# Score maxima of a windowed attention layer: 32-row strip products replaced by 128-row products of spread queries, and a new order of the unit ends

### Which function is being tuned?

```python
B, SQ, SKV, D, H = (2, 256, 256, 128, 16)
W = D // H                                  # 8 per head
...
q = _heads(x_q @ Wq.T + bq)                 # here 1024 queries, 16 heads
k = _heads(x_k @ Wk.T + bk)                 # here 6404 keys
v = _heads(x_v @ Wv.T + bv)
scores = jnp.einsum('bhqw,bhkw->bhqk', q, k) / np.sqrt(W).astype(np.float32)
m = mask[:, None, None, :].astype(scores.dtype)
scores = scores - 10000.0 * (1.0 - m)
p = jax.nn.softmax(scores, axis=-1)
h = jnp.einsum('bhqk,bhkw->bhqw', p, v)
...
x = x + _L0_xattn_ref(_layernorm(x, axis=-1), ctx_1024, ctx_1024, mask_BxS2_ik0, ...)
```

### What was edited?

- Before, a product of maxima contracted over the 32 partitions of one head (`strip(j)` of queries and keys). Now VectorE writes, for each group of four heads, four copies of the queries, each with the partitions of the other three heads set to zero (`wqz`, three groups at a time; the fourth is written when the first has been used). The product then contracts over all 128 partitions, with the same 416 columns.
- The ring's order is a list, read by both engines. The first 3 maxima of the unit after next come ahead of the transposition of the maxima, 13 more right behind it and 6 more ahead of the transposition of the accumulator of the unit that ended. The scores that open a unit are issued in the ordinary place, ahead of the values of the last tile.
- ScalarE copies the accumulator behind the first tile's exponentials of the next unit.
- Some waits of VectorE on its own steps go.

```diff
-UEVENTS = 43
+LEAD = 16
+SETTLE = 3
+QZ = 3
...
+        wqz = arena[:, qz_at:qz_at + QZ * 4 * SQ // 2].bitcast(F16).rearrange("p (g j n) -> p g j n", g=QZ, j=4)
+        assert QZ * 4 <= H - QUADS
...
-        wq_ready = sem("wq_ready")
+        wqz_ready = sem("wqz_ready")
...
+        ring, of_unit, t_event = [], [], {}
...
+
+        def add_max(n, at, upto):
+
+            while at < upto:
+                banks = min(1 if len(ring) % 2 else 2, UBANKS - at)
+                ring.append(("max", n, at, banks))
+                at += banks
+            return at
+
+        def add_lead(n, at):
+
+            if n + 1 < UNITS:
+                at = add_max(n + 1, 0, SETTLE)
+            t_event[n] = len(ring)
+            ring.append(("maxT", n, 0, 1))
+            return add_max(n + 1, at, LEAD) if n + 1 < UNITS else 0
+
+        add_max(0, 0, UBANKS)
+        led = add_lead(0, 0)
+        of_unit.append(len(ring))
+        for n in range(UNITS):
+            if n:
+                led = add_max(n + 1, led, led + 6) if n + 1 < UNITS else 0
+                ring.append(("accT", n - 1, 0, 1))
+            if n + 1 < UNITS:
+                add_max(n + 1, led, UBANKS)
+                led = add_lead(n + 1, 0)
+            of_unit.append(len(ring))
+        ring.append(("accT", UNITS - 1, 0, 1))
...
-                    act.wait_ge(wpv, WT * (n + 1))
-                    nc.scalar.copy(wacc[:, n % 2, :], T4[:, 3, :]).then_inc(wacc_copied, 1)
+                        if t == 0 and n:
+                            act.wait_ge(wpv, WT * n)
+                            nc.scalar.copy(wacc[:, (n - 1) % 2, :], T4[:, 3, :]).then_inc(wacc_copied, 1)
+                act.wait_ge(wpv, WT * UNITS)
+                nc.scalar.copy(wacc[:, (UNITS - 1) % 2, :], T4[:, 3, :]).then_inc(wacc_copied, 1)
...
-                def max_group(n, e, at, banks):
+                def fill(e):
+
+                    kind, n, at, banks = ring[e]
                     if e >= 2:
                         pe.wait_ge(ring_free, e - 1)
-                    for i in range(at, at + banks):
-                        qt, kc, j = i // 16, i // 4 % 4, i % 4
-                        q = 4 * (n % 2) + qt
-                        last = nc.tensor.matmul(T4[:, ring_bank(e) + i - at, 0:WCK],
-                                                qs[strip(j), n // 2, P * q:P * (q + 1)],
-                                                wks[strip(j), n // 2, WCK * kc:WCK * (kc + 1)], start=True, stop=True)
-                    last.then_inc(ring_full, 1)
...
+                    b = ring_bank(e)
+                    if kind == "max":
+                        pe.wait_ge(wqz_ready, n // 2 + 1)
+                        for i in range(at, at + banks):
+                            qt, kc, j = i // 16, i // 4 % 4, i % 4
+                            q = 4 * (n % 2) + qt
+                            last = nc.tensor.matmul(T4[:, b + i - at, 0:WCK], wqz[:, n // 2 % QZ, j, P * q:P * (q + 1)],
+                                                    wks[:, n // 2, WCK * kc:WCK * (kc + 1)], start=True, stop=True)
+                    elif kind == "maxT":
+                        pe.wait_ge(wmaxsel_ready, n + 1)
+                        for t in range(4):
+                            last = nc.tensor.transpose(T4[:, b, P * t:P * (t + 1)], wmaxsel[:, t, :], ident)
+                    else:
+                        pe.wait_ge(wacc_copied, n + 1)
+                        for t in range(4):
+                            last = nc.tensor.transpose(T4[:, b, P * t:P * (t + 1)], wacc[:, n % 2, P * t:P * (t + 1)],
+                                                       ident)
                     last.then_inc(ring_full, 1)
...
-                        pe.wait_ge(wq_ready, n + 1)
+                        pe.wait_ge(ring_free, t_event[n] + 1)
...
-                for e, at, banks in max_events(0):
-                    max_group(0, e, at, banks)
-                max_transposes(0)
+                for e in range(of_unit[0]):
+                    fill(e)
                 wscore(0)
                 for n in range(UNITS):
+                    first, count = of_unit[n], of_unit[n + 1] - of_unit[n]
+                    steps = WT if n + 2 < UNITS else WT - 3
                     for t in range(WT):
-                        if t < WT - 1:
+                        if WT * n + t + 1 < WT * UNITS:
                             wscore(WT * n + t + 1)
-                        if n < UNITS - 1:
-                            for e, at, banks in max_events(n + 1)[UEVENTS * t // WT:UEVENTS * (t + 1) // WT]:
-                                max_group(n + 1, e, at, banks)
+                        for e in range(first + count * min(t, steps) // steps, first + count * min(t + 1, steps) // steps):
+                            fill(e)
                         wvalues(WT * n + t)
-                    if n < UNITS - 1:
-                        max_transposes(n + 1)
-                        wscore(WT * (n + 1))
-                    acc_transposes(n)
+                fill(len(ring) - 1)
...
+                def spread(g):
+
+                    for j in range(4):
+                        last = nc.vector.tensor_scalar(wqz[:, g % QZ, j, :], qs[:, g, :], rowsel(j), None, ALU.mult)
+                    last.then_inc(wqz_ready, 1)
+
+                def drain(e):
+
+                    kind, n, at, banks = ring[e]
+                    b = ring_bank(e)
+                    dve.wait_ge(ring_full, e + 1)
+                    if kind == "max":
+                        if at + banks == UBANKS:
+                            dve.wait_ge(ring_free, e + 1)
+                            step(nc.vector.tensor_reduce(wm16.rearrange("p (t j) -> p t j", j=4),
+                                                         wmp[:, n % 2, :].rearrange("p (t k j) -> p t j k", k=WC, j=4),
+                                                         AX.X, ALU.max))
+                            nc.vector.tensor_scalar(wmaxsel[:, :, MAX_ROW::32],
+                                                    wm16.rearrange("p (t j) -> p t j", j=4), -1.0 / SCORE, SHIFT0,
+                                                    ALU.mult, ALU.add).then_inc(wmaxsel_ready, 1)
+                            if n % 2 and n // 2 + QZ < QUADS:
+                                spread(n // 2 + QZ)
+                    elif kind == "maxT":
+                        q = qs[:, n // 2, (n % 2) * 512:(n % 2 + 1) * 512]
+                        nc.vector.tensor_tensor(q, T4[:, b, :], q, ALU.add).then_inc(ring_free, 1)
+                    else:
+                        dve.wait_ge(ring_free, e)
+                        o = T4[:, b, :].rearrange("p (t j w) -> p t j w", t=4, j=4)
+                        step(nc.vector.tensor_scalar(wrec.rearrange("p (t j) -> p t j", j=4), o[:, :, :, W0], SA, None,
+                                                     ALU.mult))
+                        step(nc.vector.reciprocal(wrec, wrec))
+                        h = h0[:, 4 * (n % 2):4 * (n % 2) + 4, 32 * (n // 2):32 * (n // 2 + 1)].rearrange(
+                            "p t (j w) -> p t j w", w=W0)
+                        nc.vector.tensor_tensor(h, o[:, :, :, 0:W0],
+                                                wrec.rearrange("p (t j) -> p t j", j=4).unsqueeze(3)
+                                                .to_broadcast([P, 4, 4, W0]), ALU.mult).then_inc(ring_free, 1)
+
+                for g in range(QZ):
+                    spread(g)
+                for e in range(len(ring)):
+                    drain(e)
+                dve.wait_ge(ring_free, len(ring))
...
```

### What did one profiled run look like?

The page is one execution under the profiler, slowest core; times in us unless marked ns, Lnnn a source line. Parts: engine busy times, 40 slices in busy tenths (PEclk is TensorE's granted clock), DMA queues, the critical chain, the costliest instruction groups (busy, mean ns, idle before and its releaser), DMA issues.

```text
span 2342.5 us, 63251 instructions
## 1 busy us (share of the span) xinstructions
PE 1973.9 (84%) x28767; PEld 1096.4 (47%) x28767; DVE 1880.9 (80%) x1967; ACT 1611.5 (69%) x1610; POOL 44.8 (2%) x25
## 2 busy tenths in 40 slices
PE   1567777777557599999999999999999999999986
PEld 0221111111134356666666666666666666666664
DVE  6875655555478788898999899899899899889975
ACT  2324444444424388888888888888888888889980
POOL 0300000000210000000000000000000000000000
PEclk9755655566779799999999999999999999999997
DMA  4000000000101000000000000000000000000000
GB/s 141 0 0 0 1 1 1 1 0 1 61 10 48 2 2 2 3 2 3 2 3 2 3 2 2 2 2 2 3 3 3 2 2 3 2 3 2 3 2 9
DMA packets 8436, 19.77 MB, mean 8 GB/s; under 512 B 1250, under 2 KB 5892, under 8 KB 7916
## 3 DMA queue, kind: packets, MB, share of 16 engines
q1 hardware_dynamic: 7480, 11.53, 1.7%
q10 hardware_dynamic: 692, 4.24, 0.5%
HBM read 15.24 MB, written 0.52 MB: 7 GB/s over the span
## 4 chain that ended last, share of the span: by engine, by line
PE 53%; ACT 20%; DVE 18%; issue 7%; DMA 1%; DVEq 1%; SPq 0%; ACTq 0%
PE S L1141 17%; PE A L929 7%; ACT probs L766 6%; ACT arena L766 6%; DVE probs L1369 5%; PE A L1158 4%; PE A L882 4%; PE A L1162 4%; PE A L1160 4%; ACT arena L764 3%; ACT arena L769 2%; PE S L916 2%; DVE xhat L1685 2%; PE A L800 1%; PE A L1075 1%
## 5 line engine op out<-in xcount | busy, mean ns | idle before, releaser
L1141 PE MATMUL S<-arena 64*128 64x512 f16 x4896 | 633.1, 378 | 50.0 <-ACT arena L766 13.8
L1682 DVE SCALAR_TENSOR_TENSOR arena<-arena 128x2048 f16<-128x2048 f32 x204 | 467.5, 2292 | 95.1 <-ACT arena L769 95.1
L1158 PEld LDWEIGHTS A<-arena 128*128 128x128 bf16 x4896 | 444.8, 98 | 98.6 <-issue 70.2
L1158 PE MATMUL A<-arena 128*128 128x65 f16 x4896 | 478.5, 193 | 6.0 <-DVE xhat L1685 4.6
L1160 PE MATMUL A<-arena 128*128 128x64 f16 x4896 | 476.7, 192 | 0.0
L1160 PEld LDWEIGHTS A<-arena 128*128 128x128 bf16 x4896 | 447.6, 98 | 5.9
L764 ACT ACTIVATE arena<-S 128x1024 f32<-128x1024 f32 x408 | 396.1, 1024 | 25.5 <-PE S L1141 15.1
L769 ACT ACTIVATE arena<-arena 128x2048 f32<-128x2048 f32 x204 | 390.2, 1913 | 6.5
L1369 DVE TENSOR_REDUCE probs<-A 128x1 f32<-128x416 f32 (+1 forms) x344 | 259.9, 798 | 152.3 <-PE A L882 142.6
L619 ACT ACTIVATE arena<-S 128x1024 f32<-128x1024 f32 x208 | 200.1, 1022 | 227.5 <-PE S L916 227.5
L1141 PEld LDWEIGHTS S<-arena 64*128 64x128 f16 x4896 | 190.7, 94 | 327.0 <-ACT probs L766 74.3
(11 more groups left out here) (232 smaller groups left out, 2511.1 us busy)
## 6 DMA issues: line engine op xcount, KB each, us to landing
arena<-in_ctx_t ACTq DMA_DIRECT2D x1, 3328.0 KB, 15.8
arena<-in_ew SPq DMA_DIRECT2D x16, 193.0 KB, 2.4
arena<-in_w SPq DMA_DIRECT2D x1, 2560.0 KB, 10.0
probs<-in_w ACTq DMA_DIRECT2D x1, 576.0 KB, 4.3
xres<-in_x SPq DMA_DIRECT2D x1, 512.0 KB, 5.9
arena<-in_wo SPq DMA_DIRECT2D x1, 512.0 KB, 4.1
arena<-in_we SPq DMA_DIRECT2D x1, 512.0 KB, 4.4
out_x<-xres SPq DMA_DIRECT2D x1, 512.0 KB, 3.2
```

The source lines that it names most:

```text
L1141: last = nc.tensor.matmul(S4[:, 2 * half + a, :], k[rows, keys], q[rows, p % 2, n], start=(i == 0), stop=(i == 2))
L1158: nc.tensor.matmul(o, p_hi, v1[:, t, a, D1:VW], start=(t == 0 and q % 3 == 0 and a == 0), stop=False, skip_group_check=True)
L1682: nc.vector.scalar_tensor_tensor(out=plow1[g % 2], in0=w, scalar=EXP_LO, in1=hi, op0=ALU.max, op1=ALU.subtract).then_inc(low_done, 1)
```

### How fast was the old version?

| what | value |
|---|---|
| median of 3 runs | 2328.1 us (2326.04 to 2337.32) |
| the profiled execution: own time / span | 2344.26 / 2342.5 us |
| PE busy | 1973.9 us (84%) |
| DVE busy | 1880.9 us (80%) |
| ACT busy | 1611.5 us (69%) |

### Did it help?

Faster: a run takes 3.4% less time than it did.

The changed kernel takes 2254.2 us (median of 4 runs, 2253.59 to 2254.61) against 2332.71 us of the kernel before in the same comparison: a ratio of 0.966, with a 95% interval of 0.962 to 0.970. The prediction was 2217 us, with a range of 2190 to 2275.

The account below looks back on a forecast made before the run. VectorE was to bound the middle units once TensorE reached 2.4 GHz: 7 x (58 - 42) = 112 us saved, some 5 us lost to spreading, a few us saved in the last unit, about -111 us, giving 2217 us (2190 to 2275).

Parts of the forecast that it names:

- the first unit's maxima: Maxima of the first unit, bound by VectorE: save nothing, and 12 spreading operations ahead of them cost some 5 us.
- the last unit: Unit with no maxima: starts at full clock after the change and saves a few us.
- the ring of three banks: Seven middle units: the ring stands still while TensorE makes a tile's value products, 1.94 us at clock 0.53.
- the clock would rise: Middle units: fuller work in rows and time brings TensorE to 2.4 GHz, needing some 2.3 us a tile.
- the contraction brings the clock: Spread products filling all 128 rows, fuller in rows and time, bring 2.4 GHz, as in the last unit.
- the order only hides the unit ends: Unit ends: the new order hides most of them; with the small work there a unit takes 42 us.
- The sum, 111 us: Whole kernel: 112 us from seven units, some 5 us lost to spreading, a few us saved in the last unit.
- a unit at 42 us: Each of seven middle units falls from 58 to 42 us: 40 us of tiles plus small work at its end.
- VectorE's waiting: Middle units' tiles: about 0.4 us of waiting a tile during values and scores, beside 2.7 us of VectorE work.
- The other side: Clock stays at 0.5 despite fuller rows, serial maxima undo the order's saving, about 2345 us; chance of slower 0.04.

### Why the prediction held, and where it was off

The main cause is TensorE's clock. In the seven units in which maxima run beside the tiles the granted clock rose from 0.56 (171 to 577 us, before) to 0.97 (177 to 484 us, after; 0.99 from 200 us on), that is from mostly 1.2 GHz to 2.4 GHz. A tile's value products then take 1.07 us instead of 1.94, and a unit 43.8 us instead of 58.4. Seven units win 102.6 us so; the first unit's maxima and the last unit lose 8.9 and 2.8 of it, and the profiled spans differ by 90.7 us. What the clock is worth shows within one kernel, at the same products: with the new order and 32-row strips side by side, tiles follow one another at 3.0 us in the mean where their value products run at 2.4 GHz and at 4.3 us where they run at 1.2. And with the new order and products that follow one another over 32 rows instead of 128, the clock was 0.67 in the stage and the kernel took 2322.0 us, against 2254.3 us with 128 rows.

The second cause is shorter unit ends, some 30 of the 102.6 us. From the last value products of a unit to the first of the next the kernel before takes 8.3 to 8.8 us, the changed kernel 3.8 to 4.6 (in the rows below, 309.74 to 313.59), at full clock, with maxima on both sides of the transposition of the maxima and the accumulator's transposition in a later tile. Without maxima around the transpositions it was 4.8 to 6.8 us. With the contraction alone, in the old order, the same stretch stays at 7.6 to 9.3 us (274.72 to 284.01 in one unit), and that kernel took 2284.3 us, 30 us more than the changed one.

```profile
309.74 1.06 PE L940 MATMUL A<-arena 128*32 128x512 f32 x8
...
311.43 0.62 PE L909 MATMUL A<-cst,probs 128*128 128x128 f32 x4
...
313.59 1.06 PE L940 MATMUL A<-arena 128*32 128x512 f32 x8
```

**That the ring of three banks, through which TensorE hands its products to VectorE, stood while TensorE was slow, and that the clock would rise: right.** The prediction read from the last unit, which had 1.00 without maxima, that the same products could run at 2.4 GHz, and expected of the fuller rows and time that they would. VectorE's wait for products of maxima went from 142.6 to 67.1 us, at the same work.

**That the contraction brings the clock and the order only hides the unit ends: wrong in its second half.** The prediction gave the clock to the spread products alone, which fill more rows and more of the time. With the order alone and the maxima still 32-row products side by side the kernel took 2234.0 us, at 1.00 in three 50 us windows of the stage and 0.85 and 0.86 in two others. With the contraction alone, in the old order, it took 2284.3 us at 0.93 over the stage (196 to 519 us). Each half brings the clock by itself, so their gains (some 109 and 59 us against the 2343.3 us of their comparison) do not add up. Since the order alone was faster, the contraction costs some 20 us on top of it: the larger gain was to be had without it.

The two halves act at different places. With the contraction alone the clock holds through a unit's tiles and falls at each unit end; with the order alone it falls amid a unit's tiles, now and then, and is back right behind the unit end; the changed kernel has neither fall in the middle units. Why the order lifts the clock is not shown. At a unit end of the kernel before TensorE waits for VectorE (0.94 us) and for ScalarE, and one could put the low clock down to such gaps; but it had fallen before that, amid the tiles (each line gives a window in us, its length, the busy us and instructions of TensorE, its weight loads, VectorE, ScalarE and GpSimd, then the granted clock):

```profile
335.00:340.00 5.00, 3.19 (x29) 0.73 (x26) 3.59 (x6) 3.82 (x4) 0.00 (x0) 0.84 0.00 0
340.00:345.00 5.00, 3.91 (x17) 0.54 (x17) 3.59 (x5) 0.06 (x1) 0.00 (x0) 0.50 0.00 0
```

TensorE of the kernel before, its timeline at this unit end:

```profile
346.16 1.12 PE L893 MATMUL A<-cst,probs 128*128 128x128 f32 x4
348.22 0.61 PE L916 MATMUL S<-arena 32*128 32x512 f16 x4 [0.94 <-DVEq L1381]
348.76 1.11 PE L902 MATMUL A<-cst,probs 128*128 128x128 f32 x4
349.95 0.61 PE L916 MATMUL S<-arena 32*128 32x512 f16 x2
350.86 0.61 PE L916 MATMUL S<-arena 32*128 32x512 f16 x2 [0.30 <-ACT arena L619]
```

With the order alone the same transpositions stand among values, scores and maxima, and the values behind them are the first at full clock after a spell at half that began some ten microseconds earlier (clock and rows of that run):

```profile
320.00:340.00 20.00, 14.53 (x102) 2.81 (x101) 14.33 (x20) 11.01 (x12) 0.00 (x0) 0.79 0.00 0
340.00:345.00 5.00, 4.38 (x21) 1.22 (x21) 3.47 (x7) 2.98 (x4) 0.00 (x0) 0.50 0.02 3
345.00:350.00 5.00, 3.59 (x32) 0.86 (x33) 4.48 (x6) 2.38 (x3) 0.00 (x0) 0.99 0.00 0
```

```profile
340.99 1.93 PE L939 MATMUL A<-arena 128*32 128x512 f32 x8
342.85 0.61 PE L926 MATMUL S<-arena 32*128 32x512 f16 x4
...
343.74 1.11 PE L908 MATMUL A<-cst,probs 128*128 128x128 f32 x4
...
345.92 1.06 PE L939 MATMUL A<-arena 128*32 128x512 f32 x8
```

The Trainium skill, TensorE: Matmul & The Clock Gate, section "What's actually happening", says that activity releases the clock and that it is set by how busy TensorE has lately been. The traces agree in part only: TensorE was busy 70% of the time at 1.00 with strips side by side (350 to 400 us), and 84.5% at 0.67 when the same strips could not overlap. Nor is that only because a slower clock makes the same products longer: the serial strips were busy 79.5% in a stretch at 1.00 (242 to 260 us) that they then lost, while 128-row products in the same order were busy 78% and held 0.99 over 290 us. Busy time alone does not sort these stretches, and the measurement decides. The order was not taken apart to the end: without the maxima around the transpositions the kernel took 2287.7 us (2275.91 to 2303.03), with the clock at 1.00 for some units and 0.57 in another.

**The sum, 111 us, was too large by 20 us in the spans.** Of the seven units the prediction expected 112 us and they gave 102.6: it had a unit at 42 us, measured 43.8. The term that was mis-sized is VectorE's waiting. The prediction had 0.4 us a tile; between 350 and 400 us VectorE is idle 10.1 of 50 us, which is 0.7 us a tile (50 us hold 14.8 tiles at 43.8 / 13 us each). Two serial products fill a pair of banks in 0.53 us where strips take 0.35. (VectorE's work went a little the other way: it was busy 225.33 of 290 us, or 34.0 us of a unit, where the forecast had some 35 in the tiles and more at the unit end.) It took the first unit's maxima to lose nothing but the spreading, 5 us; they end 8.9 us later: they start 2.1 us later (134.8 against 132.7), and the rest is that at 1.2 GHz three products in a row take 1.22 us and VectorE waits for them 0.47 us in every round, where it ran without a pause before. And it saw some 4 us saved in the last unit, because that unit would start at full clock; but its first value products took 1.93 us at 484.46 us, the clock was 0.65 from 483 to 487, and 2.8 us were lost. The three misses, 9.4, 3.9 and 6.8 us, make the 20.

**The other 16 us are the base.** The time a unit took was read from a profiled execution of 2344.26 us, and the saving was taken from a median of 2328.1 us. The kernel before varies with its clock: 2326.53 us at a mean of 0.891, 2346.74 at 0.877, in the same comparison. Subtracted from its own execution, the prediction would have been 2233 us. So part of the distance to the measured 2254.2 us is the choice of the base and not the mechanism.

**The other side,** a clock that stays at half with serial products and some 2345 us, did not come: with 128 rows the stage ran at 0.99. With serial products over 32 rows much of it came: 0.67 and 2322.0 us.

### What carries over to other kernels?

Where TensorE idles beside a clock of 0.5, look at what would bring 2.4 GHz before counting products. Try first to fill the stretches in which TensorE waits, as at the ends of loops, with work that is there anyway: here it shortened the unit ends and raised the clock too, though how it did the second stays open. Widening products with zeros also brings the clock, but serializes them, and here the reordering alone was 20 us better. Try the halves of a change one by one. And take a saving from the same execution whose rows it was read from, if the kernel's own time varies with its clock.

### What did the runs show that I had not expected?

- Products that multiply mostly zeros went with the higher clock: three quarters of each spread query are zeros, and the clock held at 0.99 over the stage, against 0.67 with serial products over 32 rows.
- The clock makes times uneven as well as long: the changed kernel lies within 1.0 us over its first four runs, the kernel before within 18.3 us, and the serial strips over 32 rows, at a mixed clock, within 33 us.
- 128 rows alone are not enough: in the first unit's maxima, with serial 128-row products at a busy share of 61% (6.14 of 10 us), the clock stayed at 0.50 for some 50 us.
- Products over different strips really overlap: three take 0.34 us at 2.4 GHz, where one takes 0.34 too. The Trainium skill, TensorEngine Tiling (Array Packing), section "Key Properties", says that tiles operate independently, and the trace agrees with this number.
